# Other routes for the first B, the second unit's silu and small operations of a state-space layer

## What was changed

- First B: TensorE no longer spreads it (`first_quarter` is gone). The transfer queue brings it like the others, ahead of the first C. Step 0's product on VectorE reads `b_all`, and the first decays no longer wait for the copy out of `decay_ps`. The weights `out_w`, `w_out`, `b_out`, `w_ffn` are requested earlier.
- The silu of unit 1's `xi` is done in the head, where the silu table is loaded already; the silu of `z` is done one unit later, and that of unit 2 together with unit 3's. The copies of unit 0's `z` out of PSUM go from step 0 to step 2.
- The scale of the experts' softmax goes from VectorE to ScalarE; the split of the entries in three bf16 parts goes to ScalarE (casts, copies) and GpSimd (differences).
- The gates of the first sequence: VectorE makes only the reciprocal, GpSimd the rest. Instead of a mask of the chosen experts, the exponentials of the marked logits are subtracted; ScalarE makes two small exponentials more per sequence.
- The residual product stays in PSUM, and the sum reads it there; one product of the modulation rows stays in PSUM too.
- Each `*_AT` entry can give a step per tile; most values are the same as before.

```diff
-EXPERT_AT = dict(max=14, exp=16, scale=18, turn=24, copy=24, mix=25, weigh=27, turn_w=41, copy_w=43)
+EXPERT_AT = dict(max=14, exp=16, scale=18, scaled=20, turn=24, copy=24, mix=(25, 25, 25, 25), weigh=27,
+                 part=(29, 33, 37), rest=(34, 38), turn_w=(41, 41, 41, 41), copy_w=(43, 43, 43, 43))
...
-               gates=20, gap=23, gates2=24, pick=22, ...
+               gates=20, gap=23, share=24, gates2=27, pick=22, ...
+FIRST_Z = 2
...
# transfer queue
-                    if g:
-                        at_least(sp, w_done, JB * (g - 1))
-                        sp.dma_start(b_all[:, q % 2], bc_dram[un, 0:1, part, :].broadcast_to([P, SQ, T]))\
-                            .then_inc(b_loaded[q % 2], 16)
+                    at_least(sp, w_done, JB * (g - 1) - 1)
+                    if g == 2:
+                        sp.wait_ge(first_w, 1)
+                    sp.dma_start(b_all[:, q % 2], bc_dram[un, 0:1, part, :].broadcast_to([P, SQ, T]))\
+                        .then_inc(b_loaded[q % 2], 16)
...
             sp.dma_start(x_in, x_seq[1]).then_inc(x_loaded, 16)
+            for dst, src in ((out_w_sb[:], out_w), (w_out_sb[:], w_out), (b_out_sb[:], b_out), (w_ffn_sb[:], w_ffn)):
+                sp.dma_start(dst, src).then_inc(out_w_loaded, 16)
             spread(0, range(2))
...
# GpSimd
+            def weigh_gates():
+                pool.wait_ge(share_made, 1)
+                after(pool.tensor_tensor(odds[:], odds[:], odds_left[:], ALU.subtract))
+                after(pool.tensor_tensor(gate[:, 0], odds[:], share[:, :, None].broadcast_to([P, TT, E]), ALU.mult))
+                for i in range(SPLIT):
+                    after(pool.tensor_copy(gate_part[:, i], gate[:, i % 2]))
+                    if i + 1 < SPLIT:
+                        after(pool.tensor_tensor(gate[:, (i + 1) % 2], gate[:, i % 2], gate_part[:, i], ALU.subtract))
+                for i in range(SPLIT):
+                    dst = parts_of(gates)[:, :, :, i, :]
+                    last = pool.tensor_copy(dst, gate_part[:, i, :, None, :].broadcast_to([P, TT, SPLIT, E]))
+                last.then_inc(gate_ready, 1)
...
# ScalarE
+            def scale_atom_weights():
+                act.wait_ge(soft_dve, 2)
+                act.activation(eaw_sb[:], eaw_sb[:], ACT.Copy, scale=eaw_s[:, 2:3]).then_inc(soft_act, 1)
...
                 if s == 0:
                     act.wait_ge(neg_a_ready, 1)
-                    act.wait_ge(first_b, 1)
...
-                if s == 0:
+                if s == FIRST_Z:
                     take_z(0, 0)
                     take_z(0, 1)
                 if s == LAST_SILU:
                     act.preload_act_table_set("silu_and_others")
+                    silu_z(UNITS - 2)
                     silu_z(UNITS - 1)
                     use_exp()
...
-                    if name == "silu":
+                    if name == "silu" and un > 1:
                         act.preload_act_table_set("silu_and_others")
                         silu_x(un, 0)
                         silu_x(un, 1)
-                        silu_z(un - 1)
+                        silu_z(un - 2)
                         use_exp()
...
             begin_conv(1, 1)
+            silu_x(1, 0)
             copy_bc(0)
             copy_dtr(0)
+            silu_x(1, 1)
             act.preload_act_table_set("softplus")
...
# VectorE
-                chain(dve.reciprocal(eaw_s[:, 2:3], eaw_s[:, 1:2]))
-                dve.tensor_scalar(eaw_sb[:], eaw_sb[:], eaw_s[:, 2:3], None, ALU.mult).then_inc(soft_dve, 1)
+                dve.reciprocal(eaw_s[:, 2:3], eaw_s[:, 1:2]).then_inc(soft_dve, 1)
...
-                dve.tensor_tensor(x1[m][:, t, :], tile_bank("attention", m, t)[:, 0:D], gates_bc[:, 0, :], ALU.mult)\
-                    .then_inc(bank_read_dve, 1)
+                src = tile_bank("attention", m, t)[:, 0:D]
+                chain(dve.tensor_tensor(src, src, gates_bc[:, 0, :], ALU.mult))
+                dve.tensor_tensor(x1[m][:, t, :], src, x_res[:, t, :], ALU.add).then_inc(bank_read_dve, 1)
                 was_read(dve, f"attention_{t}", m)
-                chain(dve.tensor_tensor(x1[m][:, t, :], x1[m][:, t, :], x_res[:, t, :], ALU.add))
...
-            dve.wait_ge(first_b_made, 1)
+            dve.wait_ge(b_loaded[0], 16)
             dve.wait_ge(first_u, 1)
-            dve.tensor_tensor(states(0), u[FWD][:, 0:1, :].broadcast_to([P, SQ, T]), decay_ps[:, 0], ALU.mult)\
-                .then_inc(w_done, 1)
-            dve.tensor_copy(b_all[:, 0], decay_ps[:, 0]).then_inc(first_b, 1)
+            dve.tensor_tensor(states(0), u[FWD][:, 0:1, :].broadcast_to([P, SQ, T]), b_all[:, 0], ALU.mult)\
+                .then_inc(first_w, 1)
```

More of the change, by code:

```diff
@@ L49 @@
 EPS = 1e-5
[L50 removed]
+ABSENT = -1000.0
 FWD, BWD = 0, 1
@@ L73 @@
 GATE_AT = (3, 5)
-EXPERT_AT = dict(max=14, exp=16, scale=18, turn=24, copy=24, mix=25, weigh=27, turn_w=41, copy_w=43)
[L77 to L80, removed]
+EXPERT_AT = dict(max=14, exp=16, scale=18, scaled=20, turn=24, copy=24, mix=(25, 25, 25, 25), weigh=27,
+                 part=(29, 33, 37), rest=(34, 38), turn_w=(41, 41, 41, 41), copy_w=(43, 43, 43, 43))
+BACK_AT = dict(join=(10, 10), stats=(11, 11), factors=(13, 13), norm=(13, 13), turn=(14, 14), affine=(15, 15),
+               attention=(14, 14), residual=(16, 16), factors2=(18, 18), norm2=(18, 18), turn2=(18, 18),
+               affine2=(20, 20), cut=20, rest=20, cut2=21, rest2=21, logits=(19, 19), gates=20, gap=23, share=24,
+               gates2=27, pick=22, copy_pick=24, turn_gate=30, copy_gate=32, value=32, product=32)
 BACK_END = UNITS * STEPS + 16
@@ L101 @@
 LAST_SILU = 49
+FIRST_Z = 2
 def front_now(s, at):
-    return [(un, name) for un in range(1, UNITS) for name, k in at.items() if s == STEPS * (un - 1) + k]
+    return [(un, name) for un in range(1, UNITS) for name, k in at.items()
+            if s == STEPS * (un - 1) + (k if isinstance(k, int) else k[un - 1])]
 def back_now(s, what, n=1):
@@ L112, in back_now, with back_tiles @@
     return i if 0 <= i < n else None
+def back_tiles(s, what):
+    return [t for t in range(TT) if s == 2 * STEPS + BACK_AT[what][t]]
 def bank_uses():
@@ L128, in bank_uses @@
             uses.append(("turn_e", 0))
-        if s == EXPERT_AT["mix"]:
+        if s == EXPERT_AT["mix"][0]:
             uses.append(("mix", 0))
-        if s == EXPERT_AT["turn_w"]:
-            uses += [(f"turn_w{i}", 0) for i in range(NCH // 4)]
+        uses += [(f"turn_w{i}", 0) for i in range(NCH // 4) if s == EXPERT_AT["turn_w"][i]]
         for what, name in (("join", "join"), ("turn", "turn_r0"), ("attention", "attention"), ("turn2", "turn_r1"),
                            ("logits", "logits")):
-            if back_now(s, what) == 0:
-                uses += [(f"{name}_{t}", 0) for t in tiles]
+            uses += [(f"{name}_{t}", 0) for t in back_tiles(s, what)]
         i = back_now(s, "pick", PAIRS)
@@ L364, in build @@
         gate_ready = sem("gate_ready")
+        share_made = sem("share_made")
+        gate_chain = sem("gate_chain")
+        entry_cut = sem("entry_cut")
+        entry_left = sem("entry_left")
         h2_cut = sem("h2_cut")
@@ L575, in times_c, with entry_rest, after @@
                     pool.tensor_tensor(states(s), states(s), c_all[:, q % 2], ALU.mult).then_inc(pool_p_done, 1)
+            def entry_rest(i):
+                pool.wait_ge(entry_cut, i + 1)
+                pool.tensor_tensor(entry[:, (i + 1) % 2], entry[:, i % 2], entry_part[:, i], ALU.subtract)\
+                    .then_inc(entry_left, 1)
+            def weigh_gates():
+                count = [0]
+                def after(ins):
+                    count[0] += 1
+                    ins.then_inc(gate_chain, 1)
+                    pool.wait_ge(gate_chain, count[0])
+                pool.wait_ge(share_made, 1)
[9 more added lines that the diff above has]
+                last.then_inc(gate_ready, 1)
             def cut_products(m, g):
@@ L583, in back @@
             def back(s):
[L584 to L588, removed]
+                for t in back_tiles(s, "factors"):
+                    finish_factors(0, 0, t)
+                for t in back_tiles(s, "factors2"):
+                    finish_factors(0, 1, t)
+                if back_now(s, "gates2") == 0:
+                    weigh_gates()
+                for i in range(SPLIT - 1):
+                    if s == EXPERT_AT["rest"][i]:
+                        entry_rest(i)
             pool.memset(ident[:], 0.0).then_inc(pool_init, 1)
@@ L645, in softmax_parts, with copy_weights, part_entries @@
                 act.activation(imp_sb[:], imp_sb[:], ACT.Identity, bias=ones_col[:]).then_inc(soft_act, 1)
[L647 to L652, removed]
+            def scale_atom_weights():
+                act.wait_ge(soft_dve, 2)
+                act.activation(eaw_sb[:], eaw_sb[:], ACT.Copy, scale=eaw_s[:, 2:3]).then_inc(soft_act, 1)
+            def copy_weights(i):
```

(83 more changed lines are left out.)

52 lines of the change are left out of this document (24 added, 28 removed).

## The program it belongs to

```python
h = ln(x) * (1 + ca) + sa
h = gelu(h @ w_in.T + b_in)
for each direction (forward, backward):            # 512 channels, 16 states
    xi, z = split(h @ in_w.T)
    xi = silu(causal_conv4(xi))
    dtr, B, C = split(xi @ xproj.T)
    dt = softplus(dtr @ dt_w.T + dt_b)
    state = exp(dt * A) * state + (dt * xi) * B    # for every position, in order
    y = sum_over_states(state * C) + xi * D
    y = (y * silu(z)) @ out_w.T
r = ln(fwd + bwd + h, g, b) @ w_out.T + b_out
x = x + ga * r                                     # |ga| at least 0.25
h = ln(x) * (1 + cb) + sb
gates = softmax of the two largest of clip(h @ gate_w.T), 8 experts
weighted = softmax(expert_atom_weights) @ atoms * sigmoid(importance)
out = h @ W.T + segment_sum(h[:, cols] * (gates @ weighted), rows)
x = x + gb * out                                   # |gb| at least 0.25
```

## Where the time went without the edit

| what | before |
|---|---|
| median of 3 runs (lowest to highest) | 375.19 us (373.53 to 376.37) |
| the profiled execution's own time | 378.42 us |
| span of its slowest core (all: 371.9 to 376.6) | 376.6 us |
| busy: TensorE, VectorE, ScalarE, GpSimd | 303.4, 290.9, 218.9, 262.6 us |
| granted TensorE clock, mean of the core | 0.886 |
| shares of the chain that ended last | PE 31%, DVE 30%, POOL 14%, ACT 12%, issue 11%, DMA 2% |
| GpSimd's products with B (L563), 63 of them | 147.4 us, 2363 ns each; idle before them 47.6 us |
| scans (L1380), 64 of them | 146.0 us |

### Profiler output for the unedited kernel

How to read it: one execution, slowest core, us unless ns; L and a number is a source line. 1 busy time by engine, 2 the same in 40 slices (tenths; PEclk the granted TensorE clock), 3 DMA queues, 4 the chain that set the end, 5 groups by cost and what they waited for, 6 DMA issues and landing times.

```text
span 376.6 us, 4392 instructions; the slowest of 8 cores (371.9 to 376.6 us)
## 1 busy us (share of the span) xinstructions
PE 303.4 (81%) x1479; PEld 243.0 (65%) x1479; DVE 290.9 (77%) x361; ACT 218.9 (58%) x487; POOL 262.6 (70%) x151
## 2 busy tenths in 40 slices
PE   1889952499949387799888699776899799989896
PEld 1855631388836265688666578555677688867684
DVE  2794649668789998768999954999999996834473
ACT  4365295868767267707777771877542742635471
POOL 5100775299999789829999995999986961930154
PEclk9997887599988979559999969995889899999999
DMA  7933201933032030302033050311304000000010
GB/s 192 286 134 100 73 1 32 256 111 107 8 112 103 11 111 4 113 0 94 18 113 104 8 172 0 111 40 73 101 12 100 0 0 2 0 2 2 6 38 30
DMA packets 9953, 26.17 MB, mean 69 GB/s; under 512 B 1157, under 2 KB 3592, under 8 KB 9738
## 3 DMA queue, kind: packets, MB, share of 16 engines
q1 hardware_dynamic: 9926, 25.88, 22.3%
q10 hardware_dynamic: 4, 0.00, 0.0%
HBM read 25.22 MB, written 0.66 MB: 69 GB/s over the span
## 4 chain that ended last, share of the span: by engine, by line
PE 31%; DVE 30%; POOL 14%; ACT 12%; issue 11%; DMA 2%; SPq 0%; DVEq 0%; POOLq 0%
POOL h L563 9%; PE y_ps L1070 8%; DVE decay_ps L1380 8%; DVE h L1380 5%; ACT decay_ps L769 5%; PE work_ps L1084 4%; POOL h L575 3%; PE work_ps L996 3%; PE work_ps L1130 3%; DVE h L1393 3%; PE decay_ps L1168 3%; DVE xi L1367 3%; PE work_ps L1200 2%; DMA h<-wmod_dram 2%; PE work_ps L1021 2%
## 5 line engine op out<-in xcount | busy, mean ns | idle before, releaser
L563 POOL TENSOR_TENSOR h<-u,bc_all 128x1024 f32<-128x1024 f32 x63 | 147.4, 2363 | 47.6 <-DVE bc_all L1613 29.3
L1070 PE MATMUL y_ps<-h,ident 128*128 128x256 f32 x512 | 129.0, 404 | 0.8 <-POOL h L575 0.8
L769 ACT ACTIVATE decay_ps<-dt,neg_a 128x255 f32<-128x255 f32 x256 | 105.9, 460 | 24.6 <-DVE h L1380 24.4
L1070 PEld LDWEIGHTS y_ps<-h,ident 128*128 128x128 f32 x512 | 103.5, 206 | 17.8 <-POOL h L575 1.2
L575 POOL TENSOR_TENSOR h<-h,bc_all 128x1024 f32<-128x1024 f32 x32 | 76.6, 2394 | 16.0 <-DVE h L1380 16.0
L1380 DVE TENSOR_TENSOR_SCAN h<-decay_ps,h 128x1024 f32<-128x1024 f32 x32 | 73.0, 2282 | 16.0 <-ACT decay_ps L769 12.9
L1380 DVE TENSOR_TENSOR_SCAN decay_ps<-decay_ps,h 128x1024 f32<-128x1024 f32 x32 | 73.0, 2280 | 7.6 <-ACT decay_ps L769 6.7
L1393 DVE TENSOR_TENSOR h<-decay_ps,bc_all 128x1024 f32<-128x1024 f32 x32 | 39.2, 1225 | 2.2
L996 PE MATMUL work_ps<-h_t,in_w_sb 128*128 128x256 f32 x112 | 27.9, 400 | 5.7 <-ACT z L712 4.6
L1130 PE MATMUL work_ps<-h_part,col_pick 128*128 128x256 bf16 x192 | 25.2, 290 | 6.1 <-ACT first_picked L839 2.5
L580 POOL TENSOR_TENSOR h<-first_picked,h 128x512 bf16<-128x512 f32 x8 | 10.6, 1349 | 27.6 <-ACT h L819 27.6
(11 more groups left out here) (181 smaller groups left out, 391.4 us busy)
## 6 DMA issues: line engine op xcount, KB each, us to landing
bc_all<-bc_scratch SPq DMA_DIRECT2D x31, 512.0 KB, 4.1
in_w_sb<-in_w_dram SPq DMA_DIRECT2D x4, 512.0 KB, 11.9
h<-wmod_dram SPq DMA_DIRECT2D x1, 1024.0 KB, 14.6
out_w_sb<-out_w_dram SPq DMA_DIRECT2D x1, 1024.0 KB
xproj_sb<-xproj_dram SPq DMA_DIRECT2D x1, 640.0 KB, 11.8
x_buf<-x_dram SPq DMA_DIRECT2D x2, 256.0 KB, 5.3
h<-wmod_dram SPq DMA_DIRECT2D x1, 512.0 KB, 6.6
dt_w_sb<-dt_w_dram SPq DMA_DIRECT2D x1, 512.0 KB, 12.9
```

The lines of the kernel that those rows point to most:

```text
L563: pool.tensor_tensor(states(s), u[d][:, j:j + 1, :].broadcast_to([P, SQ, T]), b_all[:, q % 2], ALU.mult).then_inc(w_done, 1)
L769: last = act.activation(decay_ps[:, k % 2, i, lo:hi], dt[d][:, j, lo:hi], ACT.Exp, scale=neg_a[:, d, j, SQ * q + i:SQ * q + i + 1])
L1070: last = pe.matmul(y_ps[:, j, :], ident[:], states(s)[:, i, :], start=False, stop=(q == NQ - 1 and i == SQ - 1), skip_group_check=True)
```

## A guess before measuring

The prediction took the first steps to be bound by one chain: first B, decays on ScalarE, scans, TensorE's first sum, then GpSimd. Head 9, scale 4, gates with sums and mask 3, minus 2: 14 us, so 361 us, range 353 to 369.

## Timing with the edit

The kernel now needs 3.2% less time.

| what | before | after |
|---|---|---|
| median (lowest to highest), same session | 375.53 us (373.53 to 376.37) | 364.34 us (362.32 to 372.28) |
| ratio after/before, 95% interval | | 0.9681 (0.9643 to 0.9719) |
| profiled execution's own time | 378.42 us | 362.32 us |
| span of the slowest core; mean of the eight | 376.6; 373.7 us | 360.5; 359.3 us |
| granted TensorE clock by core | 0.886 to 0.901 | 0.866 to 0.928 |

The kernel became 11 to 12 us faster, 3.2% by the ratio. So leads read from this pair are somewhat too large for the time.

A forecast was written before the change was run, and what follows sets the result against it.

The forecast's parts named there:

- The head gives 9 us: First steps: with three links of the chain cut, GpSimd resumes near 66.5 instead of 76.19 us; little is taken back.
- 4 to 5 us because the z copies move behind the second decays: Head: the second scan, at 48.94 us behind decays queued after z copies, can start near 43 to 45.
- 3 of silu: Head: the 1.15 us silu, z silu and two table loads leave ScalarE's stream, some 4.7 us, of which 3 count.
- about 2 of first B: Head: the copy of B delayed the first scan to 42.00 us; a transfer should land near 38.5, saving about 2.
- Of the scale's 6.3 us, 4 stay: 8x64 scale, moved to ScalarE: GpSimd had run ahead and TensorE waits for VectorE, so 4 of 6.3 us stay.
- Gates, mask and residual sums give 3 us, since TensorE is nearly full: Gates take VectorE about 7 us, but TensorE waits only 2.54 at 294.03; with residual sums and mask, 3 us gained.
- 2 us go back to new work: About ten small GpSimd operations, two more tail exponentials and a TensorE perhaps at a lower clock cost 2 us.
- A lower clock, or first B landing late behind the weights: Slow side: late first B, gates' chain on GpSimd holding up products, lower TensorE clock; near 380 us, slower by over 1% 0.03.

The follow-up runs named there:

- the bank wait back: Changed kernel, but TensorE waits for both banks (B/C rows, step sizes) before its first x projection; median 371.27 us, profiled execution 364.16 us.

## Review

### Why the prediction was right in its sum and wrong in its parts

The main cause of the gain is that tiny VectorE operations no longer stand still beside GpSimd, and the second is an earlier start of the steps. The forecast was 14 us from four terms, the measured gain 11 to 12; that it lay near is in part luck, since the terms missed in both directions. With the 8x64 expert scale put back on VectorE alone the kernel took 370.41 us instead of 364.34; with the gates put back alone, 368.87; with all the small operations back and only the changes ahead of and in the first steps kept, 371.33, against 375.5 to 377.1 for the kernel before. The changed kernel was not timed in one session with these three; one that differed from it by the place of two copies was, and took 364.07.

The cause of the long operations is the neighbour. With the scale on VectorE it took 6.33 us while GpSimd ran three products in a row, and 0.24 us, on the same engine, at a step where GpSimd was idle. The trace of the kernel before already holds such pairs, in the view by source line (duration ns min/median/max). In each of the first two groups below some instances lie beside GpSimd's products and others in the tail, where GpSimd is idle; the last two are one line of the program, first beside GpSimd's products and then in the tail:

```profile
L1448 DVE SCALAR_TENSOR_TENSOR gate<-odds,share,kept x4: 222/586/2384, 282.7 to 347.4; 128x8 f32<-128x8 f32 x4
...
L1464 DVE CAST gate_part<-gate x6: 174/174/2285, 286.0 to 348.4; 128x16 bf16<-128x16 f32 x6
...
L1420 DVE TENSOR_TENSOR late<-late x2: 1196/1668/2141, 247.5 to 251.0; 128x256 f32<-128x256 f32 x2
L1420 DVE TENSOR_TENSOR x_last<-x_last,late x2: 424/424/425, 336.4 to 338.1; 128x256 f32<-128x256 f32 x2
```

The residual sum did not even change its engine: it reads one input from PSUM now, and beside GpSimd it takes 0.42 us, as in the tail:

```profile
236.81 0.42 DVE L1480 TENSOR_TENSOR late<-work_ps,late 128x256 f32<-128x256 f32 x1
```

The Trainium skill, in "SBUF — State Buffer", section "Who interferes with whom", says that a VectorE instruction with two SBUF inputs contends with a GpSimd instruction that reads SBUF, that a tensor_scalar or a cast can in its 2-port modes, if its operands meet their conditions, and that one with at most one SBUF input outside those modes does not. This case agrees: 6.33 us (tensor_scalar), 2.285 us (cast) and 2.141 us (two SBUF inputs) beside GpSimd, 0.42 us with one of two inputs in PSUM. By the same section of the Trainium skill the instruction that issues first keeps the other blocked for its whole length. The gates' operations agree: put back on VectorE, two of them took 2.27 and 2.40 us and each ended with one GpSimd product of 2.34 to 2.35 us. The scale does not: it was blocked for three in a row, 6.28 to 6.33 us on every core, and the measurement decides. Why it alone waited for three is not known.

Point by point, with what the prediction had said. A lead is how much earlier the scan of a step (there are 64) starts than in the kernel before, as a mean over the eight cores of the two profiled executions.

- *The head gives 9 us.* Over-sized. The lead is 6.6 us at step 8, and kept alone the head's changes gave 4 to 6 us of time. The prediction read the slowest core, where GpSimd first ran at 40.18 us; on core 4 of the same execution it did at 37.55. On core 0 the lead was indeed 8.2 us, on cores 4 to 7 3.8 to 5.7. That little of it would be taken back later held: with the head's changes alone the lead was 6.2 us at step 8 and 5.6 at step 63.
- *Within the head: 4 to 5 us because the z copies move behind the second decays, 3 of silu, about 2 of first B.* The attribution failed. With the z copies at step 0 again the kernel took 364.07 us, with the silu back 365.25, with the first B back on TensorE step 8 came at the same time. The gap from the first to the second scan did shrink, from 5.8 to 3.5 us, but two parts of the change do that: z copied later, or TensorE free earlier for z's product. That either is enough fits the single reversals; both together were not reversed. The silu costs in the head (1.5 us) half of the 3.0 us that it saves by the third scan, and 0.9 are left at step 8.
- *Of the scale's 6.3 us, 4 stay.* Under-sized: 6.1 stayed. GpSimd was ahead there, as the prediction said, but ScalarE and TensorE both waited for VectorE (7.54 and 7.05 us in these rows of before), and put back alone the scale cost nearly its whole length: the wait was on the path.

```profile
132.69 1.67 ACT L769 ACTIVATE decay_ps<-dt,neg_a 128x255 f32<-128x255 f32 x4 [7.54 <-DVE h L1380]
...
133.38 1.19 PE L1067 MATMUL y_ps<-xi,diag_d 128*128 128x256 f32 x2 [7.05 <-DVE y_t L1411]
```

- *Gates, mask and residual sums give 3 us, since TensorE is nearly full.* Under-sized: the gates alone gave 4.5, and the residual sums 2.4 us of lead at step 49. The mechanism was right: the lead reached 19.1 us at step 57 and fell back to 13.9 by step 63.
- *2 us go back to new work.* Under-sized. From step 19 to 39 3.8 us went back, where the kernel with the entries on VectorE lost only 0.4 (6.1 to 5.7). 2.6 of them have one cause in the rows: the split of the entries now goes from ScalarE to GpSimd and back, and ScalarE waited 4.24 us, ahead of the next decays, for a 0.43 us difference on GpSimd. The lead fell by 2.6 us at just these steps in every kernel with the new split, and by 0.0 in the one with the old. So this part of the change cost time in these traces; it was not put back by itself. It is part of why the pieces do not add: 6.1 + 4.5 us for scale and gates, but 7.0 for all small operations.
- *A lower clock, or first B landing late behind the weights.* These were the prediction's ways to a slow result. The mean clock is mixed, 0.866 to 0.928 against 0.886 to 0.901. The late first B came in part: on five of the eight cores the first scan stood for it, 0.9 to 2.9 us behind its decays, about 1 us on the mean of all eight. On core 5 the decays were ready at 36.8 us and the first scan started at 39.74, behind this product:

```profile
38.41 1.23 DVE L1661 TENSOR_TENSOR h<-u,bc_all 128x1024 f32<-128x1024 f32 x1 [3.93 <-DMA bc_all<-bc_scratch]
```

That fits the small worth of the transfer: with TensorE spreading the first B again step 8 came at the same time.

So 9 + 4 + 3 - 2 = 14 came out as about 5 + 6.1 + 4.5 and, as the remainder, about 4 back, 11 to 12 us in all: errors of both signs that nearly cancelled. What stays open is how the head's 6.6 us divide. In the kernel before TensorE's granted clock from 24 to 40 us was 0.72 to 0.96 on all eight cores, and in the changed kernel 0.99 to 1.00 (the windows view, core 0 of each, before first; the clock is the third figure from the end):

```profile
24.00:40.00 16.00, 13.58 (x41) 6.89 (x40) 10.66 (x21) 7.50 (x14) 0.00 (x0) 0.72 0.34 99
```

```profile
24.00:40.00 16.00, 14.88 (x71) 9.82 (x70) 10.54 (x23) 12.67 (x27) 1.47 (x1) 1.00 0.60 142
```

On core 0 the first x projections took 6.16 us before and, in two pieces, 4.2 after. The cores of before divide by it. On cores 4 to 7, with a clock of 0.95 to 0.96, the changed kernel's lead was 0.3 us at the first scan, 2.0 at the second, 5.0 at the third and 4.8 at step 8; on cores 0 to 3, with 0.72 to 0.83, it was 2.5, 5.4, 8.4 and 8.4. So some 3.6 us of the lead on these four cores go with the low clock of that one execution, though other causes were not excluded. Where the clock was nearly full, the first scan gained 0.3 us (the prediction had 2; the silus in the head take 1.5 of it), the second 1.7 more (4 to 5) and the third 3.0 more (3). None of the reversals brought the low clock back on more than one core, so why it fell in the one trace of before is not known.

### What to carry to other kernels

Where GpSimd works without a break, look for VectorE operations whose time has nothing to do with their size (6.3 us for 8x64), and compare them with the same instruction where GpSimd is idle: move them to ScalarE, keep one input in PSUM, or put them where GpSimd waits. Do not hand them to a full engine in a chain with another one: for the 0.43 us step on GpSimd ScalarE waited 4.24 us, and 2.6 us of lead were lost. Read a head on several cores before pricing it, since the slowest core of one execution (40.18 us) can stand 2.6 us behind another (37.55) that runs the same program.

### What the runs showed of the hardware that was not expected

- One 8x64 operation of VectorE waited through three GpSimd products that follow each other, from 115.15 to 121.48 us, and for 6.28 to 6.33 us on all eight cores of three kernels. It is not the rule for such a stream: the gates' operations of 128x8 came in behind one product each (2.27 and 2.40 us).
- Not every small VectorE operation waits. In the changed kernel, beside a GpSimd product running from 254.01 to 256.81 us, two MAX8 took 0.24 us and two tensor_scalar of 128x1 0.21 us; the 128x128 reciprocal took 0.92 us inside another product.
- It goes the other way too. VectorE's first product reads two SBUF tensors now, and where it starts first, GpSimd's first product beside it takes 3.3 instead of 2.35 us, as in the row of core 1 with the bank wait back, below. On core 6 of the changed kernel GpSimd started first (34.41 us), and VectorE's product took 3.38 instead of 1.23 us.

```profile
38.96 3.32 POOL L573 TENSOR_TENSOR h<-u,bc_all 128x1024 f32<-128x1024 f32 x1 [28.08 <-DMA bc_all<-bc_scratch]
```
